# Attention spaced out, weight sums from slot 55, and quarters of X moved through GpSimd's queue

**Profile.** The page is one execution under the profiler, slowest core; times in us unless marked ns, Lnnn a source line. Parts: engine busy times, 40 slices in busy tenths (PEclk is TensorE's granted clock), DMA queues, the critical chain, the costliest instruction groups (busy, mean ns, idle before and its releaser), DMA issues.

```text
span 1033.3 us, 20039 instructions; the slowest of 8 cores (998.9 to 1033.3 us)
## 1 busy us (share of the span) xinstructions
PE 968.0 (94%) x5613; PEld 518.4 (50%) x5613; DVE 618.3 (60%) x1362; ACT 489.3 (47%) x804; POOL 120.5 (12%) x146
## 2 busy tenths in 40 slices
PE   8999899889948999997999999999999999999997
PEld 7666566556624344543444454545454454544443
DVE  5666766655616465782647656684738756474655
ACT  2345435545615556552555555553545554355420
POOL 6600000000004000010200110020200211010200
PEclk9999999999979999998999999999999999999999
DMA  9999944995996545699656876577976869589932
GB/s 182 173 181 174 180 99 129 209 254 129 203 180 191 148 101 125 166 206 207 200 156 196 217 214 177 178 208 195 198 204 187 243 193 166 150 264 238 317 118 82
DMA packets 129738, 189.50 MB, mean 183 GB/s; under 512 B 66144, under 2 KB 80608, under 8 KB 129632
## 3 DMA queue, kind: packets, MB, share of 16 engines
q1 hardware_dynamic: 97520, 83.32, 34.7%
q10 hardware_dynamic: 23184, 82.88, 28.5%
q0 software_dynamic: 8928, 22.02, 13.3%
HBM read 160.04 MB, written 31.46 MB: 185 GB/s over the span
## 4 chain that ended last, share of the span: by engine, by line
PE 64%; DMA 18%; DVE 6%; issue 5%; ACT 3%; SPq 2%; POOL 1%; DVEq 0%; ACTq 0%; POOLq 0%
PE psW L803 23%; PE psO L836 22%; DMA pT<-pr 9%; PE psO L973 7%; PE psW L860 6%; DMA stack<-w 3%; PE psA L872 3%; DMA stack<-xn_tm 2%; DMA out<-stack 2%; DMA ws<-lg 1%; PE psA L927 1%; PE psA L882 1%; PE psA L898 1%; SPq L1519 1%; DVE stack L1078 1%
## 5 line engine op out<-in xcount | busy, mean ns | idle before, releaser
L803 PE MATMUL psW<-stack,W_sb 128*128 128x512 bf16 x1536 | 392.3, 380 | 23.0 <-DMA stack<-xn_tm 13.5
L836 PE MATMUL psO<-stack 128*128 128x512 bf16 x1248 | 329.2, 384 | 1.4 <-DVE X L1126 1.2
L803 PEld LDWEIGHTS psW<-stack,W_sb 128*128 128x128 bf16 x1536 | 149.5, 98 | 207.1 <-issue 33.2
L836 PEld LDWEIGHTS psO<-stack 128*128 128x128 bf16 x1248 | 122.0, 99 | 143.3 <-issue 8.3
L1078 DVE SCALAR_TENSOR_TENSOR stack<-stack,Rp_sb,psW 128x512 f32<-128x512 bf16 x96 | 71.6, 746 | 148.1 <-ACT stack L1290 147.9
L860 PE MATMUL psW<-stack,W_sb 128*128 128x256 bf16 x976 | 125.6, 274 | 15.1 <-DVE u L1063 13.9
L1290 ACT ACTIVATE ss<-psW,ph_sb 128x512 bf16<-128x512 f32 x96 | 65.9, 687 | 149.9 <-PE psW L803 145.4
L973 PE MATMUL psO<-stack 128*128 128x512 bf16 x512 | 127.7, 384 | 4.3 <-DMA stack<-w 3.5
L1290 ACT ACTIVATE stack<-psW,ph_sb 128x512 bf16<-128x512 f32 x96 | 66.2, 689 | 133.0 <-PE psW L803 132.9
L1078 DVE SCALAR_TENSOR_TENSOR u<-ss,Rp_sb,psW 128x512 f32<-128x512 bf16 x96 | 71.5, 745 | 92.8 <-ACT ss L1290 92.0
L860 PEld LDWEIGHTS psW<-stack,W_sb 128*128 128x128 bf16 x976 | 94.2, 98 | 49.3 <-issue 22.5
(11 more groups left out here) (92 smaller groups left out, 740.6 us busy)
## 6 DMA issues: line engine op xcount, KB each, us to landing
stack<-ws ACTq DMA_DIRECT2D x156, 512.0 KB, 5.3
X<-x SPq DMA_DIRECT2D x32, 512.0 KB, 7.0
out<-X SPq DMA_DIRECT2D x52, 256.0 KB, 3.4
X<-x SPq DMA_DIRECT2D x40, 256.0 KB, 5.5
W_sb<-ws SPq DMA_DIRECT2D x12, 512.0 KB, 10.3
W_sb<-w POOLq DMA_DIRECT2D x20, 256.0 KB, 17.0
stack<-w POOLq DMA_DIRECT2D x20, 256.0 KB, 32.7
X<-b2rep POOLq DMA_DIRECT2D x8, 512.0 KB, 9.5
```

Of the source, the lines that this page charges most:

```text
L803: mm = e.matmul(psW[w % 2][:], w1_block(c, k), xs[s % 2][:, :, k, :], start=(k == 0), stop=(k == NCD - 1), skip_group_check=True)
L836: mm = e.matmul(psO[2 * PIPE[s, m] + t][:], lhs[:, t * 128:(t + 1) * 128], rhs, start=(c == 0), stop=(c == LAST_OF[m]), skip_group_check=True)
```

**Old kernel.**

| | before |
|---|---|
| time, median of 3 runs | 1034.12 us (1023.7 to 1036.37) |
| time of the profiled execution | 1034.81 us |
| its span on the slowest core (core 2) | 1033.3 us |
| spans of the other cores | 998.9 to 1029.6 us |
| granted TensorE clock, core 2 / core 1 (998.9 us) | 0.982 / 0.996 of full speed |
| TensorE busy | 968.0 us (94%) |
| VectorE / ScalarE / GpSimd busy | 618.3 / 489.3 / 120.5 us |
| DMA, mean rate | 183 GB/s, 189.50 MB |
| SyncE-side queue q1 / ScalarE-side q10 / software q0, share of 16 DMA engines | 34.7% / 28.5% / 13.3% |
| stores `ws<-stack` of 128 KB | 32, 8.4 us from issue to landing |
| stores of quarters `out<-X` (52) and `out<-stack` (12) | 3.4 and 6.3 us to landing |

**Task.**

```
xn  = layernorm(x)                                   # x: [16, 2048, 1024] f32
att = softmax(causal(xn Wq (xn Wk)^T / sqrt(128))) (xn Wv) Wo      # d_k = 128
h   = xn W1 + b1                                     # W1: [1024, 4096]
q   = h + 0.1 * (cos(th)*wr + sin(th)*wi) * wi * sin(th + 0.1 h)
out = x + att + relu(q) W2 + b2                      # W2: [4096, 1024]
```

**Modification.** The sums for chain 3 move from the late, in-place stretch (slots 104 on) into the staged one, which begins at slot 55 in place of 69; only chain 1 is still built over W2. Staging places 6 and 7 (in K_fm) are used for the first 48 sums only. ReLUs go to ScalarE from slot 56 on in place of 64. The second tile's logits, exponential and transposition are 2 to 4 slots later, the products with V are 4 and 7 slots later, values 7 slots later; the chains' attention terms follow (`ready`). The first quarters are loaded one by one at slots S0+12 on, two slots apart. `store_quarter` and `load_quarter` move from `sync` to `gpsimd`, whose queue then issues these transfers.

```diff
@@ -43,7 +43,7 @@
 NW = S0 + NSUP * NCF
 SEND = S0 + 2 * NCF * NSUP
 NRING = 5
-STAGED_AT = 69
+STAGED_AT = 55
 KEPT_AT = 104
 NPIECE = len(PIECES)
 FIRST = [sum(PIECES[:p]) for p in range(NPIECE)]
@@ -71,7 +71,7 @@
 
 QK_AT = {20: 0, 28: 1, 37: 2}
 QK_AT.update({32 * (g - 1) + 3: g for g in range(XBAR - 1, NG)})
-VV_AT = {slot + 1: g for slot, g in QK_AT.items()}
+VV_AT = {slot + (1 if g < XBAR else 8): g for slot, g in QK_AT.items()}
 LOGITS_AT, PROBS_T_AT, MOVE_AT, EXP_AT, PV_AT = {}, {}, {}, {}, {}
 LOAD_AT, STATS_AT, NORM_AT, TRANS_AT, RES_LOAD_AT, B2_AT, WO_AT = {}, {}, {}, {}, {}, {}, {}
 LAGS = {}
@@ -123,13 +123,13 @@
     _base, _a = 32 * (_g - 1), 2 * _g
     for _s in range(n_seg(_a)):
         LOGITS_AT[_base + 5 + _s] = (_a, _s)
-        LOGITS_AT[_base + (16, 18, 20, 21)[_s]] = (_a + 1, _s)
-    EXP_AT[_base + 10], EXP_AT[_base + 22] = _a, _a + 1
-    MOVE_AT[_base + 13], MOVE_AT[_base + 25] = _a, _a + 1
-    PV_AT[_base + 23], PV_AT[_base + 34] = _a, _a + 1
+        LOGITS_AT[_base + (18, 20, 22, 24)[_s]] = (_a + 1, _s)
+    EXP_AT[_base + 10], EXP_AT[_base + 26] = _a, _a + 1
+    MOVE_AT[_base + 13], MOVE_AT[_base + 29] = _a, _a + 1
+    PV_AT[_base + 27], PV_AT[_base + 41] = _a, _a + 1
     _few = 2 if _a % 16 >= 4 else 3
     for _s, _e, _left in ((12, 14, _few), (14, 17, 3), (17, 19, 4),
-                          (24, 26, _few), (26, 29, 3), (29, 33, 4)):
+                          (28, 30, _few), (30, 33, 3), (33, 37, 4)):
         for _slot in range(_base + _s, _base + _e):
             LAGS[_slot] = _left
 
@@ -200,7 +200,7 @@
 
 
 def on_act(u):
-    return (4 <= u < RELU_ACT and u % 2 == 0) or u >= 64
+    return (4 <= u < RELU_ACT and u % 2 == 0) or u >= STAGED_AT + 1
 
 
 ACT_RELUS = [u for u in range(NW) if on_act(u)]
@@ -344,7 +344,7 @@
 def ready(s, m, c):
 
     if c == "o":
-        return start_of(s, 0) + (37 if m in (6, 2) else 8)
+        return start_of(s, 0) + (45 if m in (6, 2) else 13)
     if m == 3:
         return start_of(s, c) + 6
     if m == 4:
@@ -365,7 +365,7 @@
             more[e + d] = more.get(e + d, 0) + (1.25 if n_keys(J) > 1024 else 1.0)
     at, outs, stores, loads, b2s = {}, {}, {}, {}, {}
     acc, nxt, slot, empty = 0.0, 0, S0, {}
-    filled = {(0, r, h): S0 + 28 for r in range(2) for h in range(2)}
+    filled = {(0, r, h): S0 + 33 for r in range(2) for h in range(2)}
 
     def may_go(s, m, c, tiles):
         j = 7 * s + CHAINS.index(m)
@@ -426,8 +426,9 @@
                                 key=OUT_NO.get)
            for s in range(NSUP) for t in range(2) for r in range(2) for h in range(2)}
 QUARTERS = [(t, r, h) for r, h in ((0, 1), (1, 1), (1, 0), (0, 0)) for t in range(2)]
-QUARTER_AT[S0 + 12] = [(0,) + q for q in QUARTERS]
-QUARTER_B2_AT[S0 + 18] = [(0,) + q for q in QUARTERS]
+for _n, _q in enumerate(QUARTERS):
+    QUARTER_AT.setdefault(S0 + 12 + 2 * _n, []).append((0,) + _q)
+    QUARTER_B2_AT.setdefault(S0 + 16 + 2 * _n, []).append((0,) + _q)
 B2_QUARTER_NO = numbered(key for slot in sorted(QUARTER_B2_AT) for key in QUARTER_B2_AT[slot])
 
 LATE = (5, 7, 1)
@@ -461,13 +462,16 @@
 
 
 BUILDS_AT = {}
-for _n in range(3 * HALF):
-    BUILDS_AT.setdefault(STAGED_AT + int(_n * 0.58), []).append(((4, 6, 7)[_n % 3], _n // 3))
+for _n in range(4 * HALF):
+    BUILDS_AT.setdefault(STAGED_AT + int(_n * 0.6), []).append(((4, 6, 7, 3)[_n % 4], _n // 4))
 for _c in range(HALF):
-    BUILDS_AT.setdefault(KEPT_AT + int(_c * 1.4), []).extend([(3, _c), (1, _c)])
+    BUILDS_AT.setdefault(KEPT_AT + int(_c * 1.4), []).append((1, _c))
 BUILD_NO = numbered(key for slot in sorted(BUILDS_AT) for key in BUILDS_AT[slot])
 NBUILD = len(BUILD_NO)
 NSTAGE = 8
+STAGE_OF = [n % NSTAGE if n < 48 else n % 6 for n in range(4 * HALF)]
+STAGE_USES = [STAGE_OF.count(i) for i in range(NSTAGE)]
+STAGE_TURN = [STAGE_OF[:n].count(STAGE_OF[n]) for n in range(4 * HALF)]
 
 
 def granules():
@@ -695,7 +699,7 @@
         def granule_given(e, s, key, b):
             kind, what = GIVEN[s, key, b]
             if kind == "kept":
-                e.wait_ge(l_kept[what // 4], 16 * 8)
+                e.wait_ge(l_kept[what // 4], 16 * 4)
             elif kind == "turn":
                 left_w2(e, what)
             elif kind == "item":
@@ -710,14 +714,14 @@
             e.wait_ge(l_plain, 16 * 8)
 
         def staged(n):
-            i = n % NSTAGE
+            i = STAGE_OF[n]
             if i < 4:
                 return lg[:, 1024 + 256 * i:1280 + 256 * i].bitcast(BF16)
             return (pT if i < 6 else K_fm)[:, 1024 + 512 * (i % 2):1536 + 512 * (i % 2)]
 
         def stages_left(e, *places):
             for i in places:
-                e.wait_ge(l_stage[i], 16 * (3 * HALF // NSTAGE))
+                e.wait_ge(l_stage[i], 16 * STAGE_USES[i])
 
         def ws_block(m, q):
             at = (CHAINS.index(m) * 4 + q) * 128
@@ -1087,14 +1091,14 @@
                 if m == 4:
                     e.wait_ge(l_w2[PIECE_OF[c]], 16)
                     e.wait_ge(l_w2[PIECE_OF[HALF + c]], 16)
-                if m in (3, 1):
+                if m == 1:
                     e.wait_ge(s_second, TURN_DONE[TURN_CALL[NU - NCF + c]])
-                    e.wait_ge(s_build, BUILD_NO[7, c])
+                    e.wait_ge(s_build, BUILD_NO[3, c])
                     e.wait_ge(l_plain, 16 * 8)
-                    out_block = block(0, 1) if m == 3 else block(0, 0)
+                    out_block = block(0, 0)
                 else:
-                    if n >= NSTAGE:
-                        e.wait_ge(l_stage[n % NSTAGE], 16 * (n // NSTAGE))
+                    if STAGE_TURN[n]:
+                        e.wait_ge(l_stage[STAGE_OF[n]], 16 * STAGE_TURN[n])
                     out_block = staged(n)
                 x, y, op = {3: ((0, 1), (1, 1), ALU.subtract), 4: ((1, 0), (0, 0), ALU.subtract),
                             6: ((0, 0), (0, 1), ALU.add), 7: ((1, 0), (1, 1), ALU.add),
@@ -1371,12 +1375,12 @@
                 s, m, q = block
                 i, turn = RING_PLACE[block]
                 if n is None:
-                    e.wait_ge(l_kept[i // 2], 16 * 8)
+                    e.wait_ge(l_kept[i // 2], 16 * 4)
                 else:
                     e.wait_ge(s_item, n)
                 if s == 0:
-                    if m in (3, 1):
-                        e.wait_ge(l_kept[q], 16 * 8)
+                    if m == 1:
+                        e.wait_ge(l_kept[q], 16 * 4)
                     elif m in (2, 5):
                         e.wait_ge(l_plain, 16 * 8)
                     else:
@@ -1431,6 +1435,54 @@
                 e.wait_ge(s_eps, tile + 1)
                 e.tensor_tensor(rs[i][:, 1:2], rs[i][:, 0:1], fc_sb[:, 1:2],
                                 ALU.pow).then_inc(s_pow, 1)
+
...
+            def load_quarter(s, t, r, h):
+                i = 2 * r + t
+                if s > 0:
+                    e.wait_ge(l_ro[r][h], 32 * s)
+                elif R_BEFORE[i] is None:
+                    left_w2(e, X5_COL // D)
+                    left_w2(e, X5_COL // D + 1)
+                else:
+                    wait_emptied(R_X[i], ("stored", R_BEFORE[i]))
+                tile = tile_at(s, t, r)
+                e.dma_start(X[R_X[i]][:, h * 512:(h + 1) * 512],
+                            x_in[tile * 128:(tile + 1) * 128, h * 512:(h + 1) * 512]).then_inc(
+                                l_rx[r][h], 16)
+
+            def store_quarter(s, t, r, h):
+                i = 2 * r + t
+                tile = tile_at(s, t, r)
+                e.wait_ge(s_evict, OUT_NO[OUTS_OF[s, t, r, h][-1]])
+                e.dma_start(out[tile * 128:(tile + 1) * 128, h * 512:(h + 1) * 512],
+                            X[R_X[i]][:, h * 512:(h + 1) * 512]).then_inc(l_ro[r][h], 16)
 
             def add_b2(tile):
                 buf = RES_X[tile]
@@ -1475,6 +1527,10 @@
                     power(STATS_AT[slot])
                 if slot in B2_AT:
                     add_b2(B2_AT[slot])
+                for key in STORE_OUT_AT.get(slot, []):
+                    store_quarter(*key)
+                for key in QUARTER_AT.get(slot, []):
+                    load_quarter(*key)
                 for s, t, r, h in QUARTER_B2_AT.get(slot, []):
                     cols = X[R_X[2 * r + t]][:, h * 512:(h + 1) * 512]
                     e.wait_ge(l_b2sb, 16)
@@ -1515,11 +1571,10 @@
                 n = BUILD_NO[m, c] - 1
                 e.wait_ge(s_build, n + 1)
                 dst = ws_block(m, c // 4)[:, c % 4 * 512:(c % 4 + 1) * 512]
-                if m in (4, 6, 7):
-                    e.dma_start(dst, staged(n)).then_inc(l_stage[n % NSTAGE], 16)
+                if m != 1:
+                    e.dma_start(dst, staged(n)).then_inc(l_stage[STAGE_OF[n]], 16)
                 else:
-                    at = c * D + (512 if m == 3 else 0)
-                    e.dma_start(dst, W2_sb[:, at:at + 512]).then_inc(l_kept[c // 4], 16)
```

(44 more changed lines are left out.)

**Predicted.** TensorE was taken to bound the kernel, busy for 968.0 of 1033.3 us. Passage and clock -16, probabilities -6, ReLUs -2, GpSimd as issuer +2 made -22 us, so 1012 us; range 996 to 1034 us.

**Effect.** New time over old: 1.0065, so slower.

The changed kernel took 1037.68 us (median of 20 runs, 1029.41 to 1084.34); the kernel before, run beside it as often, 1033.98 us (1020.25 to 1045.21). The ratio is 1.0065, 95% interval 1.0039 to 1.0092: a small loss, 3.7 us by the medians and 6.7 us by the ratio, where a gain of 22 us had been forecast. Now and then an execution of any of these kernels is disturbed and takes some per cent longer; the ratios leave such runs out, the medians do not.

The account below looks back on a forecast made before the run.

Parts of the forecast that it names:

- The forecast gain: Whole kernel: the summed terms -16 - 6 - 2 + 2 = -22 us; faster by over 2% was put at 0.47.
- stall at the passage into the wide phase: First wide product's 13.5 us wait for the transposed load of tokens: two thirds, 9 us, was to come back.
- 7 us of clock: 200 to 370 us: half of the 13.5 us of work held back by the granted clock was to come back.
- later products with the probabilities: Products 4 and 7 slots later: half of the 12.4 us wait for transposed probabilities was to go, 6 us.
- 2 us for ReLUs on ScalarE: ReLUs on ScalarE from slot 56: might save 2 of the 13.9 us of waits behind VectorE's hidden units.
- the price of GpSimd as issuer: Quarters issued by GpSimd: should cost about 2 us, at the last stores and at delayed sums.
- The strongest way to the other side: GpSimd's order: a third of 66.7 us of store waits reaches TensorE on top of slower landings, 1044 us.
- The b2 half of it: GpSimd's order: waits for quarters' stores to land stand ahead of the b2 adds, which VectorE waits for in order.

**Why the prediction was wrong.**

**The forecast gain was there.** The prediction had said that moving half of the late stores forward and the quarters off SyncE's queue would give back 9 us of the 13.5 us stall at the passage into the wide phase and 7 us of clock. The trace shows the stall gone, and from 270 to 370 us a clock of 1.00 on every core where it had been 0.90 on the slowest, with 13 us more of TensorE's work. The prediction had put 6 us on later products with the probabilities; their wait fell from 12.4 to 2.7 us on the slowest core, and with moves made slow by small packets the old attention slots cost some 6 us. Its 2 us for ReLUs on ScalarE came (14.7 to 12.6 us of waits, mean of eight cores). With these slow moves and the quarters left on SyncE's queue, the rest of the change took 1003.6 us against 1027.5 us for the kernel before: 24 us, as the prediction had summed. The stall at the passage was gone there too, so the quarters need not have left SyncE's queue for it. Where moves were quick, in large packets, the same comparison showed nothing (1005.3 against 1003.8 us).

**The step that failed is the price of GpSimd as issuer, put at 2 us.** This is the main cause of the measured outcome; runs show it with plain moves, and with the transposes it is in part argued. Moving the quarters to GpSimd's queue cost 8 us where moves were fast (the kernel before with fast plain moves, with and without this part: ratios to before 0.986 and 0.978), and 16.5 us where they were slow (1020.2 against 1003.6 us with the quarters on SyncE's queue). In the changed kernel itself, with transposed moves, the loss is 4 to 7 us (medians, ratio); if the rest of the change is worth 24 us there too, GpSimd's queue costs 28 to 31 us. That is an estimate: no run put the quarters back with the transposes in place, and with small-packet moves the whole change still won 7 us (1020.2 against 1027.5 us), so the transposes must make the new queue dearer by another 11 to 14 us for the account to close. The price has two parts that were measured:

- *The end.* From VectorE's last add to the end of the span it took 3.1 to 3.8 us with the last stores issued by SyncE and 10.5 us with GpSimd, in every pair looked at. The prediction had counted a slower store; the store lands as fast (2.6 against 2.3 us), and what follows it is longer by most of 7 us.
- *Late b2 adds.* VectorE waited for GpSimd's adds for 2.5 to 15.9 us on each core, and never before the change. The waits for stores to land did not grow in total (67.5 us against 66.7 us on SyncE's queue). Near 730 us the quarter loads left some 4 us late, because a power of the layer norm stood ahead of them in GpSimd's order and waited for VectorE, and they landed 13 to 17 us after their issue, beside transposed moves that took 20 and 25 us. The add then came at 726 us, VectorE stood for 9.2 us, and TensorE, which has two banks, for 8.2 us. Near 970 us, where TensorE stopped for up to 10.9 us, the load landed after 23.9 us beside seven loads of 512 KB on SyncE's queue, and the next stores stood behind the b2 adds. With the quarters on SyncE's queue, in order between its other transfers, the wait for the adds was absent on all eight cores, with fast plain moves and with slow.

The Trainium skill, page "DMA: Bandwidth & Descriptors", section "Queues, rings and completion order", says that each DMA engine takes turns between the queues that have work for it, a packet at a time. The slow landings on both sides near 730 us, with three queues in use at once (41.3%, 28.6% and 20.9% of the engines' time from 700 to 732 us), agree with it. The same page's table "Issuing engine by pattern" gives simple loads and stores to SyncE; the 8 and 16.5 us measured here speak for it.

**The strongest way to the other side was nearly right.** The prediction had named GpSimd's order as the way to a loss: store waits ahead of powers and b2 adds, VectorE behind them, with 1044 us. The b2 half of it happened. The powers were not late (VectorE's waits for them come to 1.2 us a core, as before); it was the other way about, and a power held up the loads. The measured 1037.7 us lies between that case and the forecast range, which ended at 1034 us.

**What stays open.** About half of TensorE's new wait comes near 450 us (10.1 of 20.2 us on core 7, 12.7 of 25.8 on core 1), where VectorE waits for the one token buffer while the move before it is still reading it: 8.8 us on core 3, 17.9 us on core 7, at most 2.0 us before the change. With plain moves, in large or in small packets, no piece of this wait was over 2.6 us. On the six cores where it matters, the first two moves at this place took 18 to 30 us; on the two others they took 11 to 15 us, and the wait was at most 0.6 us; the plain moves of small packets took under 15 us there. The slots of the three moves that meet here are unchanged. What changed beside them is the queue of the quarters, and also the slots of some attention work (values, the second tile's logits and exponential). GpSimd's queue is the likely cause, but that is argued, not shown, and the spacing of attention is not ruled out here: the run with the old slots had plain moves, which do not bring the wait.

**What to carry to other kernels.**

A queue that looks like a bottleneck may also be what keeps bulk transfers out of the way of small-packet moves: before moving transfers to another engine's queue, look which transfers the old order kept apart, and what waits for each of them in order. Price a transfer issued by GpSimd at the end of a kernel apart from the rest, by the time from the last add to the end of the span: here it was 10.5 us against 3.8 us, so the last stores at least belong to a hardware queue (they were not tried there alone). Look also at what stands ahead of a transfer in the new engine's order: here a small power that waited for VectorE held four loads for 4 us. And test a change of several parts by part, since here a gain of some 24 us and a larger loss hid each other.

**What the runs showed of the hardware.**

- A DMA transpose was dear under load: replacing all 50 by plain moves of almost the same bytes on the same queue took 2.2% off the kernel before (1003.8 us). On core 2 a packet of 256 bytes took 18 ns in the median either way, but 36 ns in the mean in the kernel with transposes and 19 ns with plain moves. The transposed probabilities of tiles 14 and 15 landed in 9 to 19 us before and in 6 to 28.5 us after the change, plain ones of the kernel before in 5 to 12 us.
- After the last transfer issued by GpSimd has landed, the span goes on for some 7 us with no engine seen at work; after SyncE's last one, for 1.4 us in the kernel before (landed at 1031.9, end at 1033.3 us).
- A quarter load issued by GpSimd took it 0.54 to 0.6 us; the 96 loads and stores of quarters are the 50 us that it is busy for more.
